# One pass for the attention scores on four row groups of the array, a new order of banks, and a transposed expert MLP

## The chip, the cores and the metric

One core of one Trainium2 chip. The metric is the device time in microseconds (us). Engines: PE is the matmul engine (PEld its weight loads), DVE, ACT and POOL are the vector, scalar and general engine, SP issues most DMAs. Results of matmuls land in PSUM, which has eight banks of 512 fp32 columns on 128 partitions.

## The reference

The input is x with 8 batches of 1024 tokens of 256 values. Per batch, with modulation vectors from the conditioning (ca, sa, ga, cb, sb, gb; ga and gb kept at least 0.25 in size):

```
h   = layernorm(x) * (1 + ca) + sa
v,p = ln(h) @ W_in;  q = ln_q(h) @ Wq + bq;  k = ln_k(h) @ Wk + bk      # 16 heads of 32
q,k = softmax over the 32 values of a head;  k smeared with the token before
a   = tril((q/s)(k/s)^T * mask);  o = (a / (rowsum(a) + eps)) @ v         # 8 heads decaying, 8 plain
x1  = x + ga * ln_out(silu(p) * o @ W_out)
h2  = layernorm(x1) * (1 + cb) + sb
w   = h2 @ router;  the 127 tokens with the largest w are gathered and go through:
      rmsnorm, q/k/v with rotary angles, softmax attention among them with the mask,
      @ wo, residual, rmsnorm, gelu(@ w1) @ w2, residual, times w;  the others keep h2
out = x1 + gb * that
```

## The kernel before

**Slots.** A slot is one tile of 128 tokens; a batch has eight (i = 0 to 7), and t = 8b + i. For the attention, each slot does the work of its tile, the next tile's key and query projections (t + 1), the tail of the tile before (output projection, the two layer norms, the store) and the first layer norm of tile t + 3. Attention runs as a chunked scan: the scores inside a tile are 16 matmuls of 32 rows, one per head, and what lies before the tile comes from a state of 32 x 32 per head (`Sc`), updated by 16 matmuls per slot (`u`, L877).

**The order is written out by hand.** Each engine has its own `slot_work`, a straight list of instructions and semaphore waits; an engine never goes past a wait. `after(eng, sem, n)` is a wait that says when a buffer or bank is free. On PE the list of a slot is: key projection of t + 1 into bank 1 with its bias (L736 to L746); query transposes into bank 2 (L838); smeared keys into bank 3 (L814, and L821 for i > 0); the two biases for v and p, the v and p projections into banks 4 and 5; scores of row groups 0 and 1 into banks 2 and 3 (L801); key transposes into bank 1 (L850); query projection of t + 1 into bank 0 and its bias; the z transposes of tile t + 2 (L729); denominators (L787); scores of row groups 2 and 3 into banks 2 and 3 once DVE has multiplied the first two away; the output projection of t - 1 into bank 1 (L793); `u` into bank 0; state (L884); gate transposes (L779); values (L894). A scores call is

```
for g in range(G):
    for r in (r0, r0 + 1):
        q = slice(QUAD * r, QUAD * (r + 1))
        mm = pe.matmul(ps[:, 2 + r % 2, g * P:(g + 1) * P], ksT[q, g, :], qT[q, g, :], start=True, stop=True)
```

**The expert part of batch b - 1 is spread over the slots of batch b.** It is cut into named parts (`ffn(b, part)`), and `PART_AT` gives each part a hook number h. Slot i has hooks 4i, 4i + 1, 4i + 2 and 4i + 3 on every engine, at a fixed place of its list: on PE 4i stands ahead of the scores, 4i + 1 ahead of the output projection, 4i + 2 ahead of the values and 4i + 3 behind them; on DVE 4i stands behind the first product of scores and mask (L1555), 4i + 1 behind the second (L1572), 4i + 2 behind the gated output `ogT` (L1464) and 4i + 3 in the next slot behind the shifted keys; on ACT 4i + 3 stands in the next slot ahead of the exponentials of the keys and `vp_out`, 4i behind `vp_out`, 4i + 2 ahead of `z_high`. On POOL 4i stands between the product `qz` (L576) and the product of gate and reciprocal (L582), for which PE's gate transposes wait, 4i + 1 behind that one and ahead of `xb` (L591) and the two powers for the tail's layer norms (L539, `rstd3` and `rstd4`), 4i + 3 at the start of the next slot. `rstd3` is waited for by `tail_d` on DVE (L1500), which stands ahead of the gated output of the slot.

The parts on which the text below draws: `rank0` to `least` (each of 8 columns of router values compared with all 1024, DVE L1641, ACT L1220 and L1222), `thr`, `place` (which token gets which of the 127 places, DVE L1659 to L1675), `index` (PE L921; POOL gathers the tokens, L628), `index2` (POOL gathers angles and mask rows, L637, L639), `norm`, `hn`, `qkv`, `rope`, `mask`, `scores0` and `scores1` (L964; ACT's exponentials L1243), `probs0` and `probs1` (transposes L980), `values` (L998), `foT` (transposes of the attention's result, L1004), `wo` (L1009), `w1` (L1021), `gT` (transposes of the gelu's result, L1027), `w2` (L1033; POOL scatters the rows, L648). All of them use banks 6 and 7.

Batch 0 has no expert part beside it, and that of batch 7 runs behind the last slot, part after part.

## Time and profile before

| | us |
|---|---|
| median of 3 runs | 1716.92 (1691.45, 1716.92, 1717.0) |
| profiled execution | 1702.06, its span 1700.3 |
| busy in the span: PE, PEld, DVE, ACT, POOL | 1463.7, 990.2, 1239.5, 671.7, 755.1 |
| mean granted clock of PE | 0.892 of full |

The profile is of one execution, on one core. The share of an engine is its busy time over the span. The clock of PE is granted in stretches at one of two levels, full (2.4 GHz) or half (1.2 GHz); the mean of 0.892 says how long it stood at either. The first 98 us prepare weights; then come 64 slots until about 1576 us, and the last expert part until 1700. In timelines a line gives the start, the time from the first start to the last end of a merged group, the engine, line, operation, tiles, shape and count; in brackets stands the engine's idle time before it and who ended it. Matmuls overlap, so the distance from one start to the next says more than a duration. An fp32 matmul shows as two records.

### The profile page before, as it was taken

What the parts mean: (1) busy time and instruction counts of PE and PEld (TensorE: products, weight loads), DVE (VectorE), ACT (ScalarE), POOL (GpSimd) and SP (SyncE); (2) the same over time, 40 slices, a digit from 0 to 9 for tenths busy, and PEclk for the clock granted to TensorE, in tenths of its full rate; (3) what the DMA queues carried; (4) which work ended last, traced back from release to release, by engine and by line L of the source; (5) the groups of instructions that cost most, each with busy time, mean ns of one, the idle gap of its engine ahead of it and who ended that gap; (6) DMA issues with size and microseconds to landing.
All of it is one profiled execution on the core that took longest, in us unless ns stands there. A gap on an engine that the chain in (4) does not pass through costs nothing. (4 is left out here: it accounts for less than half of the span.)

```text
span 1700.3 us, 42993 instructions
## 1 busy us (share of the span) xinstructions
PE 1463.7 (86%) x17176; PEld 990.2 (58%) x17176; DVE 1239.5 (73%) x3017; ACT 671.7 (40%) x1294; POOL 755.1 (44%) x1135
## 2 busy tenths in 40 slices
PE   4299998999989998999989999899989998999245
PEld 1156666676556665566656665566656665667133
DVE  5589889866988679876887669876897779865421
ACT  2343444343524345343533345344433445342121
POOL 3444554633554344633555244633555344633300
PEclk8599998989989898998989799998999999998556
DMA  6000011100111001100101001100101001100100
GB/s 202 30 8 23 27 39 36 43 23 12 48 20 43 14 23 39 38 28 11 48 17 46 11 23 42 37 27 14 48 18 46 14 22 41 35 16 8 28 14 3
DMA packets 66838, 53.67 MB, mean 32 GB/s; under 512 B 33040, under 2 KB 60336, under 8 KB 66640
## 3 DMA queue, kind: packets, MB, share of 16 engines
q1 hardware_dynamic: 41136, 44.29, 8.5%
q0 software_dynamic: 25504, 6.63, 2.3%
q8 instruction: 137, 2.24, 0.5%
q14 instruction: 61, 0.50, 0.1%
HBM read 32.26 MB, written 18.40 MB: 30 GB/s over the span
## 5 line engine op out<-in xcount | busy, mean ns | idle before, releaser
L539 POOL TENSOR_TENSOR rs<-mv,nhalf 128x1 f32<-128x1 f32 x192 | 109.5, 570 | 284.1 <-DVE mv L1382 283.8
L736 PE MATMUL ps<-Whl,zT 128*128 128x512 f16 x512 | 205.6, 402 | 34.2 <-DVE t L1486 17.8
L582 POOL TENSOR_TENSOR gate<-gate,rec 128x512 f32<-128x512 f32 x64 | 67.2, 1049 | 315.6 <-DVE rec L1457 315.4
L738 PE MATMUL ps<-Whl,zT 128*128 128x512 f16 x512 | 204.4, 399 | 0.0
L739 PE MATMUL ps<-Whl,zT 128*128 128x512 f16 x512 | 204.0, 398 | 0.0
L801 PE MATMUL ps<-qkt 32*128 32x128 f32 x2048 | 159.4, 294 | 0.1
L793 PE MATMUL ps<-Wo_s,ogT 128*128 128x256 f32 x512 | 155.2, 457 | 3.8 <-DVE ogT L1464 3.8
L801 PEld LDWEIGHTS ps<-qkt 32*128 32x128 f32 x2048 | 134.0, 196 | 15.7 <-issue 13.1
L1414 DVE TENSOR_REDUCE qk_max<-ps 128x16 f32<-128x512 f32 x128 | 87.6, 684 | 57.4 <-PE ps L746 57.4
L793 PEld LDWEIGHTS ps<-Wo_s,ogT 128*128 128x128 f32 x512 | 112.9, 228 | 27.5 <-DVE ogT L1464 4.0
L1134 ACT ACTIVATE qk_e<-qk_e,w_max 128x512 f32<-128x512 f32 x128 | 91.5, 714 | 87.4 <-DVE qk_e L1426 68.0
L1555 DVE TENSOR_TENSOR stage<-ps,mask 128x1024 f32<-128x1024 f32 x64 | 78.0, 1218 | 46.1 <-PE ps L801 45.6
L736 PEld LDWEIGHTS ps<-Whl,zT 128*128 128x128 f16 x512 | 51.7, 101 | 102.6 <-issue 67.5
L1124 ACT ACTIVATE z<-hbuf,z_shift,rs 128x256 f32<-128x256 f32 x64 | 38.4, 600 | 173.5 <-POOL z_shift L547 173.4
L739 PEld LDWEIGHTS ps<-Whl,zT 128*128 128x128 f16 x512 | 52.1, 102 | 67.2 <-issue 11.7
L576 POOL TENSOR_TENSOR qkt<-qkt 128x512 f32<-128x512 f32 x64 | 82.3, 1286 | 13.5 <-DVE qkt L1447 13.5
L1447 DVE TENSOR_TENSOR_SCAN qkt<-decay,qkt,ksd 128x128 f32<-128x128 f32 x112 | 63.9, 611 | 26.5 <-ACT ksd L1149 26.2
L746 PE MATMUL ps<-bias,ones_bf 32*128 32x512 bf16 x256 | 76.8, 395 | 2.7 <-DVE ogT L1464 2.7
L553 POOL TENSOR_TENSOR zhl<-z,zhl 128x256 f16<-128x256 f32 x64 | 43.3, 677 | 79.1 <-ACT zhl L1128 79.1
L738 PEld LDWEIGHTS ps<-Whl,zT 128*128 128x128 f16 x512 | 52.1, 102 | 44.7 <-issue 8.1
L894 PE MATMUL ps<-stage,v 128*32 128x128 f32 x2048 | 75.4, 292 | 0.0
L1572 DVE TENSOR_TENSOR stage<-ps,mask 128x1024 f32<-128x1024 f32 x64 | 74.7, 1167 | 0.8 <-PE ps L801 0.7
(329 smaller groups left out, 3469.5 us busy)
## 6 DMA issues: line engine op xcount, KB each, us to landing
xt<-in_L_attn_x_dram SPq DMA_DIRECT2D x64, 128.0 KB, 3.5
out_dram<-ob SPq DMA_DIRECT2D x64, 128.0 KB, 1.7
x_rows<-x SPq DMA_DIRECT2D x64, 128.0 KB, 2.5
mod_b<-mod_rows SPq DMA_DIRECT2D x8, 640.0 KB, 4.4
mod_f<-mod_rows SPq DMA_DIRECT2D x8, 384.0 KB, 5.2
Wf<-in_L_ffn_w_dram SPq DMA_DIRECT2D x2, 1024.0 KB, 8.7
mod_a<-mod_rows SPq DMA_DIRECT2D x8, 256.0 KB, 3.8
big<-in_L_wmod_dram SPq DMA_DIRECT2D x1, 1536.0 KB
```

Source lines behind the costliest of these rows:

```text
L539: pool.tensor_tensor(dst, src, nhalf[0:dst.shape[0], :], ALU.pow).then_inc(done, 1)
L576: pool.tensor_tensor(qz, zcum, qT, ALU.mult).then_inc(qz_ready, 1)
L736: pe.matmul(ps[:, bank, :], zT[:, i % 2, 0, c, :], Whl[:, 0, c, nn], start=(first and c == 0), stop=False)
L738: pe.matmul(ps[:, bank, :], zT[:, i % 2, 0, c, :], Whl[:, 1, c, nn], start=False, stop=False)
L739: mm = pe.matmul(ps[:, bank, :], zT[:, i % 2, 1, c, :], Whl[:, 0, c, nn], start=False, stop=(not first and c == DC - 1))
L746: return pe.matmul(ps[:, bank, :], ones_bf[rows, :], bias3[rows, E * n:E * (n + 1)], start=first, stop=not first)
L793: mm = pe.matmul(ps[:, 1, 0:D], ogT[:, c, :], Wo_s[:, c, :], start=(c == 0), stop=(c == EC - 1))
L801: mm = pe.matmul(ps[:, 2 + r % 2, g * P:(g + 1) * P], ksT[q, g, :], qT[q, g, :], start=True, stop=True)
L894: mm = pe.matmul(ps[q, 4, g * P:(g + 1) * P], v[:, 4 * g + r, :], probs[:, r, g, :], start=(i == 0 and g == 0), stop=True, skip_group_chec ...
L1134: act.activation(rows, rows, ACT.Exp, scale=w_max[:, n:n + 1]).then_inc((q_exp, k_exp)[n], 1)
L1414: step(dve.tensor_reduce(qk_max[:, n, :], ps[:, n, :].rearrange("p (h d) -> p h d", d=HD), AX, ALU.max))
L1555: dve.tensor_tensor(probs[:, 0:2].rearrange("p r g i -> p r (g i)"), ps[:, 2:4, :], mask[:, 0:2].rearrange("p r g i -> p r (g i)"), ALU.mu ...
```

## The change

Scores come in one pass. All 16 matmuls are issued with the row group innermost, so that four consecutive ones lie on the four groups of 32 rows, into banks 3, 4, 1 and 2. For that the banks change places: query transposes go to 3, smeared keys to 2, key transposes to 3, `u` to 2, the z transposes to 1 behind `u`, the output projection to 0. The scores now also wait for `v_ready` (bank 4) and the shifted keys (bank 1). The query's bias is put ahead of its projection, next to those of v and p; that place waits for `y_used` of two tiles before, as the key projection did until now. ACT copies v out as soon as the v half is projected (`v_out`) and the tanh of p follows behind hook 4i - 1 and the keys' exponentials (`p_out`). DVE does the second product ahead of hook 4i. PE takes hook 4i + 3 in the next slot behind the key projection instead of behind the values, and hook 4i + 1 behind the output projection instead of ahead of it.

In the expert part, the attention's values come out transposed: 32 column-tiled matmuls with 32 columns of weights, 16 for the values and 16 with ones for the denominators, so `foT` goes. The first MLP layer comes out transposed as well (16 pairs of weights and 127 tokens), so `gT` goes. Ranks are spread over three parts; all parts from `least` on move by one to three hooks, and ACT's exponentials become parts of their own (`exps0`, `exps1`).

```diff
+            def bias_q(t):
+                after(pe, q_shifted, t)
+                after(pe, y_used, t - 2)
+                put_bias(0, 0, True)
             def project_q(t, i):
                 pe.wait_ge(zT_ready, t + 1)
-                after(pe, q_shifted, t)
-                after(pe, u_ready, t - 1)
-                project(i, 0, 0, True)
-                put_bias(0, 0, False).then_inc(q_proj, 1)
+                project(i, 0, 0, False).then_inc(q_proj, 1)
             def bias_v_p(t):
                 after(pe, ogT_ready, t)
...
-                        q = slice(QUAD * r, QUAD * (r + 1))
-                        mm = pe.matmul(ps[:, 2 + r % 2, g * P:(g + 1) * P], ksT[q, g, :], qT[q, g, :],
-                                       start=True, stop=True)
-                return mm
-            def key_columns(par, rows, r, g):
-                return k_e[par][rows, HD * (4 * g + r):HD * (4 * g + r + 1)]
-            def smeared_keys(i):
+            score_bank = (3, 4, 1, 2)
+            def scores():
                 for g in range(G):
...
                 if more:
                     project_k(t + 1, i + 1)
                     bias_k()
+                if i > 0:
+                    hook(4 * i - 1)
                 pe.wait_ge(k_scaled, t + 1)
                 pe.wait_ge(q_exp, t + 1)
-                after(pe, probs_b, t)
+                after(pe, k_nat_ready, t)
                 for g in range(G):
-                    mm = pe.transpose(ps[:, 2, g * P:(g + 1) * P], q_e[:, g * P:(g + 1) * P], ident[:])
+                    mm = pe.transpose(ps[:, 3, g * P:(g + 1) * P], q_e[:, g * P:(g + 1) * P], ident[:])
                 mm.then_inc(qT_psum, 1)
+                after(pe, u_ready, t)
                 smeared_keys(i).then_inc(kT_psum, 1)
...
                 hook(4 * i)
+                pe.wait_ge(qT_ready, t + 1)
                 pe.wait_ge(ks_ready, t + 1)
-                pe.wait_ge(qT_ready, t + 1)
-                scores(0).then_inc(scores_a, 1)
                 pe.wait_ge(k_shifted, t + 2 if more else t + 1)
-                for g in range(G):
-                    mm = pe.transpose(ps[:, 1, g * P:(g + 1) * P], ksT[:, g, :], ident[:])
-                mm.then_inc(kb_psum, 1)
+                pe.wait_ge(v_ready, t + 1)
+                scores().then_inc(scores_done, 1)
                 if more:
                     project_q(t + 1, i + 1)
-                if not (last and i >= NT - 2):
-                    pe.wait_ge(v_ready, t + 1)
-                    z_transpose(t + 2)
                 denominators(t)
                 pe.wait_ge(probs_a, t + 1)
-                scores(2).then_inc(scores_b, 1)
+                for g in range(G):
+                    mm = pe.transpose(ps[:, 3, g * P:(g + 1) * P], ksT[:, g, :], ident[:])
+                mm.then_inc(kb_psum, 1)
+                if tail:
+                    pe.wait_ge(q_shifted, t + 2 if more else t + 1)
+                    output(t - 1)
+                hook(4 * i + 1)
                 pe.wait_ge(k_nat_ready, t + 1)
-                hook(4 * i + 1)
-                if tail:
-                    output(t - 1)
...
-                    pe.wait_ge(zT_ready, t + 3)
-                if i > 0:
-                    pe.wait_ge(qd_ready, t + 1)
-                    pe.wait_ge(state_ready, t)
-                pe.wait_ge(q_shifted, t + 2 if more else t + 1)
-                pe.wait_ge(v_ready, t + 1)
                 pe.wait_ge(vd_ready, t + 1)
+                pe.wait_ge(probs_b, t + 1)
                 for g in range(G):
                     for r in range(4):
                         q = slice(QUAD * r, QUAD * (r + 1))
                         val = v_dec[:, 4 * g + r, :] if g < 2 else v[:, 4 * g + r, :]
-                        mm = pe.matmul(ps[q, 0, g * HD:(g + 1) * HD], k_nat[:, g, q], val, start=True, stop=True)
+                        mm = pe.matmul(ps[q, 2, g * HD:(g + 1) * HD], k_nat[:, g, q], val, start=True, stop=True)
                 mm.then_inc(u_psum, 1)
+                if not (last and i >= NT - 2):
+                    z_transpose(t + 2, 1)
                 if i > 0:
+                    pe.wait_ge(qd_ready, t + 1)
+                    pe.wait_ge(state_ready, t)
                     for g in range(G):
...
                 hook(4 * i + 2)
-                pe.wait_ge(v_ready, t + 1)
-                pe.wait_ge(probs_b, t + 1)
                 for g in range(G):
                     for r in range(4):
                         q = slice(QUAD * r, QUAD * (r + 1))
                         mm = pe.matmul(ps[q, 4, g * P:(g + 1) * P], v[:, 4 * g + r, :], probs[:, r, g, :],
                                        start=(i == 0 and g == 0), stop=True, skip_group_check=True)
                 mm.then_inc(sums_ready, 1)
-                hook(4 * i + 3)
...
                     pe.wait_ge(s["a_used"], 2 * b + 2)
-                    for g in range(4):
-                        for r in range(4):
-                            h = 4 * g + r
-                            mm = pe.matmul(ps[kk, 7, h * FV:(h + 1) * FV], AT[kk, r, g, 0:K], vf[kk, h, :],
-                                           start=True, stop=True)
+                    for bank in (7, 6):
+                        for c in range(DC):
+                            for n in range(2):
+                                for r in range(4):
+                                    h, q = 8 * c + 2 * r + n, slice(QUAD * r, QUAD * (r + 1))
+                                    left = vf[kk, h // 2, 2 * FD * n:2 * FD * (n + 1)] if bank == 7 else ones_v[kk, n, :]
+                                    mm = pe.matmul(ps[q, bank, c * P:c * P + K], left, AT[kk, h % 4, h // 4, 0:K],
...
                     pe.wait_ge(s["hn2T_ready"], b + 1)
-                    for n in range(2):
+                    for n in range(FC):
                         for c in range(DC):
-                            mm = pe.matmul(ps[kk, 6 + n, :], hn2T[:, c, 0:K], Wf_1[:, c, 512 * n:512 * (n + 1)],
-                                           start=(c == 0), stop=(c == DC - 1))
+                            mm = pe.matmul(ps[:, 6 + n // 4, (n % 4) * P:(n % 4) * P + K],
+                                           Wf_1[:, c, n * P:(n + 1) * P], hn2T[:, c, 0:K], start=(c == 0),
+                                           stop=(c == DC - 1))
                     mm.then_inc(s["w1_psum"], 1)
...
                 act.wait_ge(qT_psum, t + 1)
-                after(act, scores_b, t)
+                after(act, scores_done, t)
                 after(act, qz_ready, t)
                 after(act, gateT_psum, t)
-                act.activation(qT, ps[:, 2, :].rearrange("p (g t) -> p g t", g=G), ACT.Copy).then_inc(qT_ready, 1)
+                act.activation(qT, ps[:, 3, :].rearrange("p (g t) -> p g t", g=G), ACT.Copy).then_inc(qT_ready, 1)
                 act.wait_ge(kT_psum, t + 1)
                 after(act, kb_psum, t)
                 after(act, zcum_ready, t)
-                act.activation(ksT, ps[:, 3, :].rearrange("p (g t) -> p g t", g=G), ACT.Copy).then_inc(ks_ready, 1)
+                act.activation(ksT, ps[:, 2, :].rearrange("p (g t) -> p g t", g=G), ACT.Copy).then_inc(ks_ready, 1)
                 shifted_keys(t)
+                v_out(t)
                 if i > 0:
                     hook(4 * i - 1)
                 if more:
                     exps(t + 1, 1, (i + 1) % 2)
-                vp_out(t)
...
                 act.wait_ge(kb_psum, t + 1)
                 after(act, u_psum, t)
-                act.activation(k_nat[:], ps[:, 1, :].rearrange("p (g t) -> p g t", g=G), ACT.Copy
+                act.activation(k_nat[:], ps[:, 3, :].rearrange("p (g t) -> p g t", g=G), ACT.Copy
                                ).then_inc(k_nat_ready, 1)
-                if not (last and i >= NT - 2):
-                    z_copy(t + 2, i)
-                hook(4 * i + 1)
                 if more:
                     exps(t + 1, 0, 0)
+                hook(4 * i + 1)
                 act.wait_ge(u_psum, t + 1)
                 after(act, state_ready, t)
-                act.activation(Uc[:], ps[:, 0, 0:G * HD].rearrange("p (g e) -> p g e", e=HD), ACT.Copy
+                act.activation(Uc[:], ps[:, 2, 0:G * HD].rearrange("p (g e) -> p g e", e=HD), ACT.Copy
                                ).then_inc(u_ready, 1)
+                if not (last and i >= NT - 2):
+                    z_copy(t + 2, i, 1)
                 act.wait_ge(gateT_psum, t + 1)
                 after(act, ogT_ready, t)
                 act.activation(gateT[:], ps[:, 5, :], ACT.Copy).then_inc(gateT_ready, 1)
...
-                dve.wait_ge(scores_a, t + 1)
+                dve.wait_ge(scores_done, t + 1)
                 after(dve, sums_ready, t)
-                dve.tensor_tensor(probs[:, 0:2].rearrange("p r g i -> p r (g i)"), ps[:, 2:4, :],
+                dve.tensor_tensor(probs[:, 0:2].rearrange("p r g i -> p r (g i)"), ps[:, 3:5, :],
                                   mask[:, 0:2].rearrange("p r g i -> p r (g i)"), ALU.mult).then_inc(probs_a, 1)
+                if more:
+                    softmax_a(t + 1, 0)
+                    sync()
+                    softmax_b(t + 1, 0, 0)
+                dve.tensor_tensor(probs[:, 2:4].rearrange("p r g i -> p r (g i)"), ps[:, 1:3, :],
+                                  mask[:, 2:4].rearrange("p r g i -> p r (g i)"), ALU.mult).then_inc(probs_b, 1)
                 hook(4 * i)
+                invert(t)
                 if more:
                     softmax_ka(t + 1, (i + 1) % 2)
-                    softmax_a(t + 1, 0)
                     sync()
                     softmax_kb()
-                    softmax_b(t + 1, 0, 0)
+                if ahead:
+                    ln_2a(b3, i3)
+                if more:
                     sync()
                     softmax_kc((i + 1) % 2)
-                if ahead:
-                    ln_2a(b3, i3)
-                invert(t)
-                dve.wait_ge(scores_b, t + 1)
-                after(dve, sums_ready, t)
-                dve.tensor_tensor(probs[:, 2:4].rearrange("p r g i -> p r (g i)"), ps[:, 2:4, :],
-                                  mask[:, 2:4].rearrange("p r g i -> p r (g i)"), ALU.mult).then_inc(probs_b, 1)
                 hook(4 * i + 1)
                 if tail:
                     tail_a(b1, i1)
...
-PART_AT = {3: ["wf"], 4: ["wbc"], 5: ["rank0"], 6: ["rank1"], 7: ["least"], 8: ["thr"], 9: ["place"], 10: ["index"],
-           12: ["index2"], 13: ["gathered"], 14: ["norm"], 15: ["hn"], 16: ["hnT"], 17: ["qkv"], 18: ["rope"], 19: ["mask"],
-           20: ["mask_sel", "scores0"], 21: ["scores1"], 22: ["probs0"], 23: ["probs1"], 24: ["values"],
-           25: ["foT", "plain", "wo", "hn2"], 26: ["hn2T"], 27: ["w1"], 28: ["with_y1", "gT"], 29: ["w2"]}
+PART_AT = {3: ["wf"], 4: ["wbc"], 5: ["rank0"], 6: ["rank1"], 7: ["rank2"], 8: ["least"], 9: ["thr"], 10: ["place"],
+           12: ["index"], 13: ["index2"], 14: ["gathered"], 15: ["norm"], 16: ["hn"], 17: ["hnT"], 18: ["qkv"], 19: ["rope"],
+           20: ["mask"], 21: ["mask_sel", "scores0"], 22: ["exps0", "scores1"], 23: ["exps1", "probs0"], 24: ["probs1"],
+           25: ["values"], 26: ["plain", "wo", "hn2"], 27: ["hn2T"], 28: ["w1"], 29: ["with_y1"], 30: ["w2"]}
 PARTS = [part for place in sorted(PART_AT) for part in PART_AT[place]]
```

## Rows read from the trace of the kernel before

**Rows 1.** The page, part 1: engine, busy us (share of span), instructions.

```profile
PE 1463.7 (86%) x17176; PEld 990.2 (58%) x17176; DVE 1239.5 (73%) x3017; ACT 671.7 (40%) x1294; POOL 755.1 (44%) x1135
```

**Rows 2.** Windows: slots 0 to 7 of one batch; then one more slot 6.

```profile
616.70:635.40 18.70, 17.58 (x192) 11.16 (x188) 15.31 (x37) 7.04 (x14) 10.65 (x18) 0.91 0.12 29
635.40:655.90 20.50, 18.12 (x264) 12.28 (x260) 19.41 (x45) 15.01 (x28) 9.66 (x15) 1.00 0.26 74
655.90:683.80 27.90, 25.21 (x273) 16.81 (x273) 24.52 (x72) 7.38 (x15) 10.15 (x17) 0.78 0.04 11
683.80:704.00 20.20, 18.09 (x256) 11.56 (x252) 14.64 (x39) 7.48 (x14) 17.59 (x20) 0.96 0.19 24
704.00:727.00 23.00, 21.20 (x275) 14.02 (x272) 21.56 (x56) 8.82 (x17) 11.71 (x20) 1.00 0.16 57
727.00:756.60 29.60, 27.03 (x317) 20.23 (x317) 20.00 (x43) 14.26 (x34) 10.66 (x19) 0.88 0.09 24
756.60:785.00 28.40, 27.93 (x301) 20.16 (x301) 18.56 (x46) 8.66 (x17) 8.92 (x14) 0.82 0.04 12
785.00:811.00 26.00, 25.17 (x288) 16.74 (x284) 15.37 (x36) 11.86 (x18) 11.06 (x15) 1.00 0.05 17
1334.10:1357.80 23.70, 23.18 (x300) 17.18 (x300) 16.41 (x39) 8.92 (x17) 9.06 (x15) 1.00 0.04 12
```

**Rows 3.** Timeline of PE in slot 3: start, us, engine, line, tile.

```profile
688.19 0.39 PE L746 MATMUL ps<-bias,ones_bf 32*128 32x512 bf16 x2
...
691.21 1.16 PE L801 MATMUL ps<-qkt 32*128 32x128 f32 x16
692.30 0.66 PE L850 MATMUL ps<-ident,qkt 128*128 128x128 f32 x4
...
694.18 0.39 PE L746 MATMUL ps<-bias,ones_bf 32*128 32x512 bf16 x1
694.50 0.40 PE L729 MATMUL ps<-ident,zhl 128*128 128x128 f16 x4
695.62 1.06 PE L787 MATMUL ps<-blocks,qkt 128*128 128x4 f32 x8 [0.72 <-POOL qkt L576]
...
697.69 1.99 PE L793 MATMUL ps<-Wo_s,ogT 128*128 128x256 f32 x8
...
703.03 1.08 PE L894 MATMUL ps<-stage,v 128*32 128x128 f32 x32
```

**Rows 4.** Lines by form, PE: the expert part's matmuls, eight batches together.

```profile
L998 PE MATMUL ps<-vf,big 127*127 127x17 f32 x256 | 35.2, 287 | 1.1 <-ACT big L1249 1.1
...
L1021 PE MATMUL ps<-Wf,hn2T 128*127 128x512 f32 x64 | 31.7, 641 | 0.5 <-ACT hn2T L1209 0.5
...
L934 PE MATMUL ps<-onehot,mrowT 128*127 128x127 f32 x128 | 17.2, 293 | 1.1 <-ACT mrowT L1209 1.1
...
L1027 PE MATMUL ps<-ident,big 127*128 127x127 f32 x64 | 8.7, 279 | 6.9 <-ACT big L1209 6.9
```

**Rows 5.** Timeline of POOL in slot 3.

```profile
695.76 2.62 POOL L637 DMA_INDIRECT trig<-trig_rows,idx_m  x1 [0.19 <-issue]
...
701.26 1.06 POOL L582 TENSOR_TENSOR gate<-gate,rec 128x512 f32<-128x512 f32 x1
...
703.51 0.54 POOL L539 TENSOR_TENSOR rs<-mv,nhalf 128x1 f32<-128x1 f32 x1
```

**Rows 6.** Timeline of DVE: the place part in slot 2, end of slot 3.

```profile
675.48 0.18 DVE L1659 COPY pre<-ps 128x32 f32<-128x32 f32 x1
...
678.37 1.65 DVE L1675 TENSOR_SCALAR onehot<-slot_f,slot 128x127 f32<-128x127 f32 x8
...
704.14 0.49 DVE L1500 SCALAR_TENSOR_TENSOR x<-t,rs,xb 128x256 f32<-128x256 f32 x1 [2.50 <-POOL rs L539]
```

**Rows 7.** Timeline of ACT in the part behind the last slot.

```profile
1649.02 2.44 ACT L1243 ACTIVATE big<-big,smx 127x127 f32<-127x127 f32 x8 [2.75 <-DVE smx L1741]
```

**Rows 8.** Timeline of PE in the same part.

```profile
1659.85 7.01 PE L998 MATMUL ps<-vf,big 127*127 127x17 f32 x32 [1.11 <-ACT big L1249]
```

117 lines of the change are left out of this document (54 added, 63 removed).

## The prediction

> **What bounds the kernel now.** I read the page first: PE is busy for 1463.7 of 1700.3 us, DVE for 1239.5, and nothing else comes near [rows 1]. That average hides who holds each slot, so the next view is the windows of one batch, slot by slot [rows 2]; the columns to compare are the length, PE's and DVE's busy time, and the clock. Slots 0, 3, 6 and 7 belong to PE. Slots 1 and 2 belong to DVE (19.4 of 20.5 and 24.5 of 27.9 us), and slot 4 nearly so (21.6 of 23.0). Slot 3 has a POOL of 17.6 in 20.2 us. The eight make 194.3 us. Slot 6 is 28.4 us at a mean clock of 0.82, and 23.7 us in a batch where the clock stayed full [rows 2]: half clock alone costs 4.7 us there. So three things must be followed: PE's work, the other engines' lists, and the clock.
>
> **Part 1, the scores in one pass.** From the start of one scores call to the next line's start is 1.09 us (691.21 to 692.30), and the second call takes as long (696.60, between the denominators and 697.69) [rows 3]. A call has 16 records on two row groups, so two records share a step of about 0.11 us. That four can share one is not shown for row groups; the nearest row is the values, 32 records on four column groups in 1.0 us [rows 3]. Bounds: nothing gained, if pairs still follow each other; 1.09 us at best. I take 1.09, since row groups that already pair without loss use separate rows of the array and now separate banks.
>
> **Part 2, the query's bias.** Standing alone it costs the turn into 32 rows and out again: 694.18 to 694.50 is 0.32 us for one matmul, and about 0.1 more before it [rows 3]. Beside the two others it costs next to nothing, as those two already take no more than one does. Minus 0.4, less 0.1 because the z transposes now stand between two tiled groups (bounds 0 and 0.3). Together: minus 1.4 us of PE per slot.
>
> **Part 3, the expert part on PE, per batch.** The values fall from 35.2/8 = 4.4 us (256 records with 127 columns of weights, 17 columns of data) [rows 4] to 64 records at the rate of the attention's values, 1.0 us for 32 [rows 3]: 2.0 us, so minus 2.4. The eight transposes of `gT` go, minus 8.7/8 = 1.1, and their wait, minus 6.9/8 = 0.9; the two of `foT`, at the same rate, minus 0.3 [rows 4]. The MLP layer goes from 31.7/8 = 4.0 us to 32 records of 127 columns; such records cost 17.2/128 = 0.134 us each, half clock included [rows 4], so 4.3: plus 0.3 (bounds minus 0.4 and plus 1). DVE's reciprocal is over 254 values instead of 16, a few tenths beside PE's work; if that cover is gone it is 0.3 us. PE thus loses 8 x 1.4 + 4.4 = about 16 us per batch; it does not all come out.
>
> **Part 4, what moves.** Here I follow the lists slot by slot, at full clock.
> - Slots 1 and 2, DVE's: 43.9 us busy of 48.4 [rows 2]. `place` leaves slot 2 for DVE's list of slot 3, 4.5 us (675.48 to the end of the eight one-hots) [rows 6]. The floor is 39.4; I take 40. Price of the spread ranks: ACT now has a compare and a square ahead of slot 2's tanh, for which DVE's gate waits, which then is late for the denominators. Minus 8.4.
> - Slot 3: the gather of the tokens now stands on POOL between `qz` and the gate product, and waits for an index that DVE writes only after its second product. Two gathers took 695.76 to 701.26, 2.75 us each [rows 5]. PE's gate transposes then wait some 2.5 us. PE also gets the index matmuls. From 20.2 to 22.
> - Slot 4: the other two gathers (5.5 us) fall behind the gate product and ahead of `xb` and `rstd3`. Already before, DVE stood 2.50 us for `rstd3` at 704.14, after POOL's power at 703.51 [rows 5, 6]. Now it is ready some 5 us after PE has ended slot 3. Queued behind it on DVE: `tail_d` to the gated output, over 2 us more. PE needs that for the biases of v and p, which it reaches about 4 us into a slot (688.19, in a slot from 683.80, partly at half clock) [rows 2, 3]: 4 us of waiting. The power of `norm` also stands at the head of POOL's slot, ahead of `qz`, and waits for DVE: some 3 us at the denominators. From 23.0 to 27.5.
> - Slot 5: `rope` in, `probs0` out (both eight transposes), minus 1.4, and the scores' half no longer waits for a copy behind the key transposes. From 29.6 to 26.5.
> - Slot 6: clean 23.7 [rows 2]; minus 1.4, 2.4 and 0.3, plus `probs0`, eight transposes like those of `gT`, 1.1, and `exps1`: 2.44 us of ACT [rows 7] ahead of a copy for which PE waits in `probs1`, with DVE's `scores1` ahead of `probs0`, together about 4. To 25.
> - Slot 7: 26.0 - 1.4 - 2.0 + 0.3 = 22.9; `hn2T` stands behind the key projection alone, but its source on DVE is behind the gated output and three short parts: plus 3, with its own transposes. To 26.
> - Slot 0: the scatter, until now ahead of `xb`, delays `qz` instead. From 18.7 to 16.5.
>
> Sum 16.5 + 40 + 22 + 27.5 + 26.5 + 25 + 26 = 183.5, minus 10.8. That is at full clock. Before, half clock cost 4.7 us in slot 6 alone; after, the small-data values are gone, but PE stands idle for about 4 us in slot 4 and 3 us in three other places, and its clock was half after such stands before (slot 2, 0.78) [rows 2]. I put 6 us on it (bounds 0 and 12). Per batch minus 4.5.
>
> SP issues the same DMAs in the same order. The setup has three small memsets more on POOL, under a load of weights: nothing, 1 us if uncovered.
>
> **The sum**, against the profiled execution of 1702 us: batch 0 without expert part, 8 x 1.4 = minus 11; seven batches at minus 4.5 = minus 32; the part behind the last slot: the values took 7.01 us at half clock [rows 8], now about 3.7, with `foT` and its copy 4 less, `gT` 2 less, the MLP layer 1 more = minus 5. Total minus 48: **1655 us** (1702 - 48 = 1654). The median of the runs, 1717, lies 15 above the profiled execution, the lowest 11 below; I make no allowance for that, so against the median it is 3.6% less.
>
> **A rule against the change.** DVE reads all scores in two products per slot, and its load does not fall: 15.3 us busy even in slot 0 with PE at 17.6 [rows 2]. PE's 17.6 goes to 16.2, so DVE is just covered. The Trainium skill, TensorEngine Tiling (Array Packing), Performance Considerations, says that tiling speeds up the matmuls but not the emptying of PSUM, which may become the bottleneck. By that rule, part 1 would be worth nothing; it is the third case below. The trace agrees for slots 1, 2 and 4.
>
> **The cases.**
> - As summed, 1655, chance 0.45.
> - The waits of part 4 overlap each other and the clock stays up: minus 10.8 per batch, 1702 - 76 - 11 - 5 = 1610. For it: the clean slot 6. Chance 0.22.
> - DVE holds every slot: batch 0 gains nothing, and the seven others 2 us each from `place` being spread: 1702 - 14 - 5 = 1683. For it: DVE's 15.3 us plus the 1 to 2 us it always stands for PE or ACT. Against: slots 6 and 7 have 10 us of room [rows 2]. Chance 0.18.
> - Four row groups do not run side by side: 64 x 1.09 = 70 back, of which the PE-held slots, five of eight, count: 1655 + 44 = 1699. Chance 0.05.
> - Slower: the gathers hold slots 3 and 4. If the token gather, its wait and the two others are all in line with PE (8.3 us of gathers instead of the 2.5 that cost before), and PE comes out of each stand at half clock, so that the v, p and query projections take 4 us more, a batch is 183.5 + 6 + 5 + 4 = 198.5 to 202. With 202: 1702 + 54 - 16 = 1740. It decides from about 4 us more than I put into slots 3 and 4. Against it: PE waits there for 7 us in my sum already. Chance 0.10.
>
> **Range and chances.** From 1600, a little under the second case, to 1708, over the third and fourth; outside are the slow case and the far side of the fast one. A measurement of this kernel tells about 2% from no change, that is 1683 to 1751 against the median of 1717. Faster: the second case and most of the first, 0.62. The same: the third and fourth, the upper side of the first and a little of the last, 0.30. Slower 0.08.
>
> **What would show it.** In the timeline of PE: one scores call of 32 records in 1.1 us, not 2.0; the bias of the query beside two others; values of the expert part in 2 us. In the windows: slots 1 and 2 together at 40; slot 4 longer than before, with DVE waiting over 5 us for POOL's `rs` in the waits; POOL's gate product late in slot 3. In the chain of waits of slot 7, `hn2T` waiting for DVE. The prediction is wrong if slots 3 and 4 keep their 43.2 us (then it is too slow by 40), or if the mean clock leaves 0.89 by more than 0.03.

## The result

The changed kernel takes 1695.4 us in the median of its runs (1688.2 to 1704.8) against 1712.4 us (1691.5 to 1717.0) before: a ratio of 0.993, 95% interval 0.9905 to 0.9954. The profiled executions stand 6.8 us apart, 1693.5 against 1700.3 us of span. The forecast was 48 us. The sign is right, the size is not: 0.7% is well under the 2% from which the prediction would call it a change. The ratio is formed from the means of the fast runs alone, those within 1.5% of the fastest of the same kernel, so it is not quite the quotient of the two medians.

The page and the windows of one batch, slot by slot, against [rows 1] and [rows 2]. Columns of a window: from:to, length, busy time and records of PE, PEld, DVE, ACT and POOL, granted clock of PE, share and GB/s of DMA.

```profile
span 1693.5 us, 43647 instructions
PE 1356.9 (80%) x17544; PEld 911.3 (54%) x17544; DVE 1304.0 (77%) x3017; ACT 660.8 (39%) x1286; POOL 771.1 (46%) x1138
```

```profile
612.30:629.90 17.60, 15.97 (x193) 10.29 (x190) 15.61 (x34) 7.36 (x14) 10.86 (x14) 0.90 0.10 25
629.90:646.80 16.90, 16.67 (x265) 11.19 (x262) 15.73 (x33) 10.80 (x20) 9.28 (x14) 1.00 0.28 88
646.80:670.50 23.70, 18.83 (x260) 11.74 (x257) 23.01 (x57) 11.43 (x23) 10.92 (x17) 0.93 0.04 13
670.50:693.60 23.10, 18.70 (x273) 12.61 (x270) 21.18 (x63) 7.03 (x14) 13.83 (x16) 0.97 0.07 15
693.60:724.60 31.00, 23.53 (x264) 14.89 (x262) 20.62 (x54) 8.31 (x18) 16.78 (x26) 0.80 0.20 47
724.60:749.10 24.50, 22.80 (x320) 16.95 (x316) 19.40 (x39) 10.91 (x24) 8.96 (x12) 1.00 0.09 24
749.10:777.30 28.20, 23.79 (x341) 16.61 (x338) 20.81 (x42) 12.02 (x26) 10.27 (x16) 0.88 0.05 16
777.30:806.90 29.60, 24.98 (x307) 18.41 (x304) 21.04 (x51) 11.34 (x18) 11.96 (x20) 0.88 0.06 20
```

PE lost 107 us of busy time and the span lost 7. DVE gained 64 us with the same 3017 instructions. Slots 0, 1, 2 and 5 are shorter than before, slots 3, 4 and 7 longer.

One batch can mislead, since the clock falls in different slots from batch to batch. So the table below has means over the seven batches with expert part beside them (s7 over the first six, as the very last slot has no key projection). A slot runs from what PE does right behind the values to the same point of the next slot, in all kernels; in those with the old attention hook 4i + 3 (`w1` for one) thus counts to the slot behind, as it does in the changed kernel by its place. "Batch 0" is slots 1 to 7 of it, "seven" the 56 slots behind. All are in us and of one execution each.

| kernel | s0 | s1 | s2 | s3 | s4 | s5 | s6 | s7 | batch 0 | seven |
|---|---|---|---|---|---|---|---|---|---|---|
| before | 17.8 | 20.5 | 27.0 | 19.9 | 23.5 | 29.7 | 27.7 | 26.1 | 133.1 | 1344.6 |
| changed | 17.2 | 17.1 | 24.0 | 22.5 | 30.4 | 24.5 | 27.2 | 29.3 | 136.9 | 1340.5 |
| e1 attention alone | 17.6 | 20.0 | 31.0 | 18.9 | 23.3 | 28.4 | 27.0 | 27.5 | 137.8 | 1355.9 |
| e2 expert part alone | 17.8 | 20.5 | 25.2 | 20.6 | 24.1 | 29.7 | 23.7 | 29.0 | 132.5 | 1335.2 |
| e3 old places | 17.6 | 18.1 | 32.4 | 19.3 | 23.9 | 25.0 | 26.0 | 29.1 | 139.2 | 1339.8 |
| e5 scores in pairs | 16.5 | 17.6 | 25.1 | 23.6 | 30.6 | 25.1 | 27.9 | 31.1 | 136.5 | 1374.3 |
| e8 MLP late | 15.5 | 18.1 | 23.7 | 23.2 | 30.8 | 24.5 | 25.6 | 26.9 | 136.9 | 1317.5 |
| e12 three mends | 16.1 | 17.5 | 24.0 | 23.0 | 28.6 | 24.5 | 26.7 | 26.5 | 135.3 | 1308.5 |
| e14 same, old attention | 16.2 | 19.2 | 22.7 | 21.3 | 31.1 | 26.3 | 25.8 | 25.8 | 134.7 | 1319.7 |

The terms of the sum on PE are there. In the timeline (start, us, engine, line, tile) one scores call of 32 records takes 1.11 us to the next line, and the expert part's 64 records for values and denominators 1.9 us from the first start to the last end, against 1.09 us for 16 records of scores [rows 3] and 4.4 us for the values [rows 4]:

```profile
770.95 1.07 PE L1003 MATMUL ps<-big,vf 127*32 127x127 f32 x32
771.84 1.05 PE L1003 MATMUL ps<-big,ones_v 127*32 127x127 f32 x32
...
813.20 1.17 PE L806 MATMUL ps<-qkt 32*128 32x128 f32 x32
814.31 0.39 PE L737 MATMUL ps<-Whl,zT 128*128 128x512 f16 x1
```

The waits are new. At the turn from slot 3 to slot 4 POOL issues two gathers (L639, L641) between the gate product and the power that DVE needs (L541). DVE stands 5.75 us for it, the gated output is late for PE's v and p biases (L747), and the denominators (L790) stand 4.69 us more, for POOL's products of q and key sums (L578). In the mean over the batches these two waits are 3.2 and 3.5 us. Timelines of POOL, of DVE and of PE (in brackets the idle time before and who ended it):

```profile
691.42 2.58 POOL L639 DMA_INDIRECT trig<-trig_rows,idx_m  x1 [0.18 <-issue]
694.31 2.55 POOL L641 DMA_INDIRECT mrow<-_ffn_attention_mask_dram,idx_m  x1 [0.30 <-issue]
696.88 0.75 POOL L593 TENSOR_TENSOR xb<-xt,mod_b 128x256 f32<-128x256 f32 x1
697.57 0.58 POOL L541 TENSOR_TENSOR rs<-mv,nhalf 128x1 f32<-128x1 f32 x1
```

```profile
698.24 0.48 DVE L1494 SCALAR_TENSOR_TENSOR x<-t,rs,xb 128x256 f32<-128x256 f32 x1 [5.75 <-POOL rs L541]
```

```profile
700.62 0.39 PE L747 MATMUL ps<-bias,ones_bf 32*128 32x512 bf16 x2 [2.04 <-DVE ogT L1458]
...
711.71 1.87 PE L790 MATMUL ps<-blocks,qkt 128*128 128x4 f32 x8 [4.69 <-POOL qkt L578]
```

In slot 7 PE stands 4.39 us for the normalized input of the MLP and comes out at half clock: the smeared keys (L819) take 1.94 us against 1.08 in a slot at full clock.

```profile
783.47 0.68 PE L1015 MATMUL ps<-ident,hn 127*128 127x127 f32 x2 [4.39 <-DVE hn L1751]
783.95 1.06 PE L845 MATMUL ps<-ident,qk_e 128*128 128x128 f32 x4
784.93 1.94 PE L819 MATMUL ps<-stage,qk_e 128*32 128x128 f32 x32
```

Batch 0, where no expert work stands beside the slots, became longer. PE reaches the denominators sooner and waits for DVE's gate there, and again for DVE's shifted queries (L796), because the output product now uses the query's bank. The lines are of slots 1 and 2; before, these had waits of 0.7 and 1.8 us for the gate and none for the output. In slot 5 (the last line) the scores also stand for ACT's copy of v, for which they did not wait before. Summed over slots 1 to 7 of batch 0, PE waits for 14.7 us, against 4.9 us before. First the kernel before, then the changed one:

```profile
109.30 1.03 PE L787 MATMUL ps<-blocks,qkt 128*128 128x4 f32 x8 [0.74 <-DVE gate L1471]
130.10 1.03 PE L787 MATMUL ps<-blocks,qkt 128*128 128x4 f32 x8 [1.78 <-DVE gate L1471]
```

```profile
105.88 1.03 PE L790 MATMUL ps<-blocks,qkt 128*128 128x4 f32 x8 [1.75 <-DVE gate L1465]
108.24 3.62 PE L796 MATMUL ps<-Wo_s,ogT 128*128 128x256 f32 x8 [0.67 <-DVE qk_e L1420]
127.28 1.02 PE L790 MATMUL ps<-blocks,qkt 128*128 128x4 f32 x8 [2.90 <-DVE gate L1465]
129.65 3.78 PE L796 MATMUL ps<-Wo_s,ogT 128*128 128x256 f32 x8 [0.67 <-DVE qk_e L1420]
...
183.21 1.84 PE L806 MATMUL ps<-qkt 32*128 32x128 f32 x32 [2.45 <-ACT v L1135]
```

### The profile page after: what moved, and what is told of

Same layout as the page of the kernel before. It is cut to its first block and busy times, and to the rows that moved or that the text cites. A ratio compares the mean times of both kernels' runs of the same rounds, so it can differ in the third digit from the quotient of the medians.

```text
span 1693.5 us, 43647 instructions
## 1 busy us (share of the span) xinstructions
PE 1356.9 (80%) x17544; PEld 911.3 (54%) x17544; DVE 1304.0 (77%) x3017; ACT 660.8 (39%) x1286; POOL 771.1 (46%) x1138
## 5 line engine op out<-in xcount | busy, mean ns | idle before, releaser
L541 POOL TENSOR_TENSOR rs<-mv,nhalf 128x1 f32<-128x1 f32 x192 | 110.1, 573 | 321.0 <-DVE mv L1376 320.8
L737 PE MATMUL ps<-Whl,zT 128*128 128x512 f16 x512 | 210.3, 411 | 16.2 <-POOL stage L536 9.2
L739 PE MATMUL ps<-Whl,zT 128*128 128x512 f16 x512 | 208.1, 406 | 0.0
L740 PE MATMUL ps<-Whl,zT 128*128 128x512 f16 x512 | 206.5, 403 | 0.0
L796 PE MATMUL ps<-Wo_s,ogT 128*128 128x256 f32 x512 | 154.3, 454 | 10.8 <-DVE qk_e L1420 9.1
L1174 ACT ACTIVATE k_nat<-ps 128x512 f32<-128x512 f32 x64 | 38.2, 597 | 272.6 <-PE ps L866 272.6
L796 PEld LDWEIGHTS ps<-Wo_s,ogT 128*128 128x128 f32 x512 | 112.2, 230 | 37.5 <-DVE qk_e L1420 19.0
L790 PE MATMUL ps<-blocks,qkt 128*128 128x4 f32 x512 | 71.3, 262 | 51.9 <-POOL qkt L578 46.4
L790 PEld LDWEIGHTS ps<-blocks,qkt 128*128 128x128 f32 x512 | 70.9, 209 | 75.2 <-POOL qkt L578 65.3
L1549 DVE TENSOR_TENSOR stage<-ps,mask 128x1024 f32<-128x1024 f32 x64 | 78.0, 1218 | 38.2 <-PE ps L806 38.2
L737 PEld LDWEIGHTS ps<-Whl,zT 128*128 128x128 f16 x512 | 52.0, 102 | 99.0 <-issue 59.7
L1130 ACT ACTIVATE qk_e<-qk_e,w_max 128x512 f32<-128x512 f32 x128 | 91.4, 714 | 28.6 <-DVE qk_e L1416 21.9
L806 PE MATMUL ps<-qkt 32*128 32x128 f32 x2048 | 83.9, 305 | 22.7 <-DVE qk_e L1416 18.8
L578 POOL TENSOR_TENSOR qkt<-qkt 128x512 f32<-128x512 f32 x64 | 81.9, 1280 | 26.9 <-DVE qkt L1441 26.9
L806 PEld LDWEIGHTS ps<-qkt 32*128 32x128 f32 x2048 | 71.0, 206 | 41.0 <-issue 39.6
L740 PEld LDWEIGHTS ps<-Whl,zT 128*128 128x128 f16 x512 | 53.1, 104 | 69.9 <-issue 16.6
L747 PE MATMUL ps<-bias,ones_bf 32*128 32x512 bf16 x256 | 57.6, 405 | 31.5 <-DVE ogT L1458 31.5
L1441 DVE TENSOR_TENSOR_SCAN qkt<-decay,qkt,ksd 128x128 f32<-128x128 f32 x112 | 65.6, 627 | 21.3 <-ACT ksd L1148 21.1
```

The costliest lines, as they stand in the source:

```text
L541: pool.tensor_tensor(dst, src, nhalf[0:dst.shape[0], :], ALU.pow).then_inc(done, 1)
L578: pool.tensor_tensor(qz, zcum, qT, ALU.mult).then_inc(qz_ready, 1)
L737: pe.matmul(ps[:, bank, :], zT[:, i % 2, 0, c, :], Whl[:, 0, c, nn], start=(first and c == 0), stop=False)
L739: pe.matmul(ps[:, bank, :], zT[:, i % 2, 0, c, :], Whl[:, 1, c, nn], start=False, stop=False)
L740: mm = pe.matmul(ps[:, bank, :], zT[:, i % 2, 1, c, :], Whl[:, 0, c, nn], start=False, stop=(not first and c == DC - 1))
L790: mm = pe.matmul(ps[:, 5, 4 * g:4 * (g + 1)], qz[:, g, :], blocks[:], start=True, stop=True)
```

## The experiments

Ratios are against the kernel before on the same chip, with 95% intervals; the changed kernel's is 0.993 (0.9905 to 0.9954). "Span" is that of the profiled execution, 1693.5 us for the changed kernel. Unless said otherwise, an edit is made in the changed kernel. The expectations give times in us, but the kernel before itself had medians from 1701 to 1712 us on the chips of these runs, so the ratio says more than the time, and the runs of one group (e1 to e4, e5 to e8, e9 to e11, e12 to e15, e16 to e18) were made on one chip each and can be compared directly.

### e1 and e2: the change in two halves

e1 is the kernel before with the new banks, scores and order of the attention and nothing else. e2 is the kernel before with the new values, layouts and MLP layer of the expert part, at the old places.

> The attention part of the change (one pass of scores, new banks, new order) on the old expert part at its old places, with its extra transposes. Theory A (the batch is set by waits for the lists of VectorE and POOL, and the work taken off TensorE lands in these waits): 1690 to 1705 us, clean slots 0 and 1 about 1 us shorter than before, the slots with expert parts about as long as before. Theory B (the one pass and the new order are worth what the prediction gave them, 1.4 us of TensorE in each of 64 slots, and only the new places of the expert part spoil it): 1640 to 1660 us.

Measured: ratio 1.010 (1.0068 to 1.0131), span 1716.4. Both theories missed: the attention part alone costs 16 us.

> The old attention with the new expert values and MLP layer (no transposes of the output and of the MLP's values), at the old places. Theory A (waits set the batch): 1700 to 1712 us. Theory B (its 4.4 us of TensorE in each of 8 batches come off whole): 1675 to 1690 us. Theory C (the two copies for the values' layout and the wider reciprocal make the chain behind it longer): 1712 to 1725 us.

Measured: ratio 0.9924 (0.9887 to 0.9961), span 1683.1: a gain of 17 us, in theory B's range, though half of what the prediction gave this part (7 x 4.4 and 5 in the tail, 36 us). The halves sum to minus 1 us, where the whole gave minus 7. Both halves stand at the old places, so the whole to compare with is e3, at minus 4 us: the halves add up as well as such runs can tell. At these places the attention part, from which the prediction took most, brought nothing. Its loss is in batch 0 (+4.7 us) and in slot 2 (27.0 to 31.0), where PE waits longer for two small expert steps of DVE:

```profile
861.42 0.32 PE L910 MATMUL ps<-ident,thr 128*128 128x128 f32 x1 [3.87 <-DVE thr L1654]
...
875.82 3.57 PE L921 MATMUL ps<-tok_f,onehot 128*127 128x1 f32 x16 [3.77 <-DVE onehot L1679]
```

Before, the same two waits of this batch were 2.5 and 1.7 us. In the mean over the batches PE's waits inside slot 2 sum to 7.9 us in e1 and to 3.5 before: 4.4 us more, where the forecast of PE's saving was 1.4.

### e3: the old places

```
...
-7: ["rank2"], 8: ["least"], 9: ["thr"], 10: ["place"], 12: ["index"], 13: ["index2"], 14: ["gathered"], 15: ["norm"], ...
+7: ["rank2", "least"], 8: ["thr"], 9: ["place"], 10: ["index"], 12: ["index2"], 13: ["gathered"], 14: ["norm"], ...
```

> The changed kernel with the expert part's steps at the places that they have in the kernel before (one place earlier from the ranks on). Theory A (the new places put waits for the gathers and for the MLP into slots 4 and 7): 1675 to 1690 us, slot 4 near 27 us in place of 30, slot 7 near 26 in place of 29. Theory B (places matter little, the lists of VectorE are full): within 5 us of 1695. Theory C (the old places fit the new order worse, since the gathers then land late): 1705 to 1725 us.

Measured: ratio 0.9976 (0.9948 to 1.0005), span 1696.7: theory B in sum, for another reason. Slot 4 does fall, 30.4 to 23.9, and slot 3 by 3.2; slot 2 grows from 24.0 to 32.4, and slot 7 stays at 29.1. The new places moved some 9 us from slot 2 to slots 3 and 4; they did not create or remove them.

### e4 and e18: what POOL beside it costs DVE

```
-                invert(t)            # reciprocal of the denominators, ahead of softmax_ka
...
                     softmax_kc((i + 1) % 2)
+                invert(t)
```

> The changed kernel with the reciprocal of the denominators back behind the k scale on VectorE, as before the change, so that POOL's gate product no longer runs beside VectorE's k scale. Theory A (the product beside it is what makes the k scale 1.10 us in place of 0.68 and the statistics 0.72 in place of 0.48): these fall back to 0.68 and 0.48, VectorE's busy time falls by some 30 to 40 us, and the time falls by 10 to 30 us, to 1665 to 1685. Theory B (the gate is then late for its transpose, which TensorE reaches earlier than before): VectorE's rows shrink as in A, but TensorE waits for the gate by 1 to 2 us a slot, and the time is 1700 to 1740. Theory C (the lengths do not come from POOL beside them): the rows stay at 1.10 and 0.72.

Measured: ratio 1.0002 (0.9973 to 1.0031), span 1697.7. The groups by line (busy, mean ns of one | idle time before), changed kernel first, e4 second:

```profile
L1432 DVE TENSOR_TENSOR qk_e<-qk_e,k_rec 128x512 f32<-128x512 f32 x64 | 70.5, 1102 | 2.2
L1391 DVE SCALAR_TENSOR_TENSOR hbuf<-xt,mv,mod_a 128x256 f32<-128x256 f32 x64 | 48.1, 752 | 14.0 <-POOL rs L541 12.2 <-DMA mod_a<-mod_rows 1.8
L1395 DVE SCALAR_TENSOR_TENSOR hbuf<-hbuf,rs,mod_a 128x256 f32<-128x256 f32 x64 | 35.5, 554 | 2.2
```

```profile
L1432 DVE TENSOR_TENSOR qk_e<-qk_e,k_rec 128x512 f32<-128x512 f32 x64 | 47.8, 747 | 2.2
L1391 DVE SCALAR_TENSOR_TENSOR hbuf<-xt,mv,mod_a 128x256 f32<-128x256 f32 x64 | 25.8, 402 | 13.8 <-POOL rs L541 12.2 <-DMA mod_a<-mod_rows 1.5
L1395 DVE SCALAR_TENSOR_TENSOR hbuf<-hbuf,rs,mod_a 128x256 f32<-128x256 f32 x64 | 45.6, 713 | 2.2
```

The first two durations fall as theory A said, and DVE's busy time with them (1304.0 to 1277.7 us): these rows, 46.9 and 30.7 us before the change, hold 41 of DVE's extra 64 us. The third goes up, as the gate product now stands beside that step in some slots. Another 12 us of the 64 are the wider reciprocal of the expert part (L1738, 8 x 1.75 us, where `frd` took 2.0 us in all). The records also say which product of POOL does it. In the changed kernel the k scale takes 1100 ns in the 53 slots in which `xb` (L593, right behind the gate product) runs beside it, and in e4, with nothing of POOL beside it, 692 ns; the first normalization step takes 723 ns beside the gate product, 485 ns in the three slots of the changed kernel without a product of POOL beside it, and 403 ns in e4. The time does not fall, as theory B said: PE now waits for POOL's gate in slots 0, 1 and 7 too, 0.5 to 0.7 us in the mean, and for 2.5 us in slot 3 (1.7 in the changed kernel).

e18 makes the same move in the version with two mends (e15, below).

> The version with two mends (1666) with the reciprocal of the denominators behind the k scale, where POOL's gate product does not run beside it. Theory A (VectorE's 25 us less of busy time shorten slots 1 to 3, since the denominators now come late anyway): 5 to 15 us below 1666. Theory B (the gate is late for its transpose in every slot, 0.7 to 2.4 us): 1666 to 1685.

Measured: ratio 0.9959 (0.993 to 0.9987), span 1685.7 against 1662.6 for e15: theory B by the ratios, 16 us above e15. The slower DVE is real and is the cheaper of the two.

### e5: what four row groups are worth

```
-                for g in range(G):
-                    for r in range(4):
+                for g, r in [(g, r0 + n) for r0 in (0, 2) for g in range(G) for n in range(2)]:
```

> The changed kernel with the 16 score products of a slot issued as two passes of two row groups, one right after the other, at the same place and into the same banks. Theory A (four row groups side by side save 1.1 us of TensorE, and where VectorE or POOL sets the slot it is lost in a wait): the last score record ends 1.0 to 1.2 us later in every slot, the slots that wait for nothing (2 to 3 of a batch) lengthen by 1 us, the others by less, and the time is 15 to 40 us above the changed kernel: 1710 to 1735. Theory B (TensorE holds every slot): 1.1 us x 64 = 70 us more, 1765. Theory C (four row groups are no faster than two): within 5 us of 1695.

Measured: ratio 1.0146 (1.0103 to 1.0189), 31.6 us above the changed kernel in the median and 37.9 in span; the profiled execution was the slowest of six, 6 us above their median. The time is in theory A's range, but the call is only 0.55 us longer by its record, not 1.0:

```profile
847.82 1.72 PE L806 MATMUL ps<-qkt 32*128 32x128 f32 x32
```

In the seven batches it costs 33.8 us in this execution, 0.60 us a slot, or 0.5 if its 6 us are taken off, so there it is paid about in full, also in slots in which PE waits: in slot 6 it still waits for 4.2 us and the slot is 0.8 us longer, since what it waits for there, ACT's exponentials in the main, starts from PE's own scores. The largest growth, in slots 2, 3 and 7, comes with a lower granted clock (0.84 in slot 3, against 0.92). In batch 0 it costs nothing (136.5 against 136.9), as there PE's waits shrink, from 14.7 to 11.3 us. And of the 1.07 us that the pass saves against two separate calls, only half comes from the four row groups; the other half comes from having one call.

### e6: the denominators later

```
-                denominators(t)      # behind project_q
...
                 mm.then_inc(kb_psum, 1)
+                denominators(t)
```

> The changed kernel with the four products of the denominators behind the transposes of k, no longer between the q projection and them. Theory A (the short order has brought them ahead of VectorE's gate and POOL's q times key sums, and their wait of 0.7 to 4.7 us is one of the new ones): the waits of this line shrink by 1 to 1.5 us a time, slots 1 to 5 of batch 0 shorten by about 1 us each, the time falls by 5 to 20 us to 1675 to 1690. Theory B (the wait is for a late list, and the transposes or the output products just wait in its stead): within 5 us of 1695.

Measured: ratio 0.9926 (0.9894 to 0.9958), span 1688.0. The median, 1688.4 us, lies in theory A's range, but it can't be told from the changed kernel by the ratio (0.993), and the batch 0 slots did not shorten by 1 us each (1.5 us in all): the wait went to the transposes of k, for DVE's masked scores. That is theory B.

```profile
106.92 0.65 PE L865 MATMUL ps<-ident,qkt 128*128 128x128 f32 x4 [2.80 <-DVE stage L1549]
...
128.34 0.66 PE L865 MATMUL ps<-ident,qkt 128*128 128x128 f32 x4 [3.99 <-DVE stage L1549]
```

### e7, e9, e10, e11: moving the gathers, and what came late

e7 takes the two gathers of index rows out of slot 3: rotation rows to the middle of slot 4, mask rows to its end. e9 puts the mask rows at the end of slot 3 and the rotation rows in the middle of slot 4. e10 adds to e9 the moves of e6 and e8. e11 is e10's expert part with the old attention, without e6's move.

> The changed kernel with POOL's gathers of the rotation rows and of the mask rows moved out of slot 3 to the middle of slot 4 and to its end; nothing else moves. Theory A (the two gathers, 5.5 us of POOL ahead of the powers that VectorE waits for 5.75 us at the end of slot 3, are what makes slot 4 30 us): slots 3 and 4 together fall from 53 us by 4 to 6 us, 7 times, to a time of 1655 to 1670. Theory B (the wait moves to the next list): less than 2 us a batch, 1685 to 1695.

Measured: ratio 1.0794 (1.0749 to 1.0839). The stall left and slots 3 and 4 fell together from 52.9 to 48.0 us, as theory A said, but slot 5 rose to 46.5, which neither theory had. The timeline of PE there and the issue rows (median us from issue to landing):

```profile
995.80 1.95 PE L935 MATMUL ps<-ident,mrow 127*128 127x127 f32 x8 [20.22 <-DMA mrow<-_ffn_attention_mask_dram,idx_m]
```

```profile
trig<-trig_rows,idx_m POOLq DMA_INDIRECT x1, 5.5
mrow<-_ffn_attention_mask_dram,idx_m POOLq DMA_INDIRECT x1, 26.7
```

> The changed kernel with the gather of the mask rows moved from the middle to the end of slot 3 on POOL, behind the power of the gathered rows, and that of the rotation rows to the middle of slot 4. The mask rows took 26.7 us from issue to landing where they were issued at the end of slot 4, and were waited for 20.2 us in slot 5. Theory A (issued some 12 us before slot 4's end they land before slot 5 asks for them, and POOL has no gather ahead of the powers of slot 3): no wait for the mask rows, slots 3 and 4 together 47 to 49 us in place of 53, the time 1655 to 1670. Theory B (the mask rows are again late by 2 to 6 us and take it all back): 1685 to 1710.

Measured: ratio 1.0173 (1.0136 to 1.021), neither theory. The mask rows were in time. The rotation rows, issued behind them on the same queue, were not; they now took 18.9 us, and DVE's rotation, and PE behind it, stood for them:

```profile
938.36 1.96 PE L964 MATMUL ps<-ident,qk_pad 127*128 127x127 f32 x8 [7.18 <-DVE qk_pad L1726]
```

```profile
936.23 0.69 DVE L1718 TENSOR_TENSOR rA<-ps,trig 127x512 f32<-127x512 f32 x1 [6.01 <-DMA trig<-trig_rows,idx_m]
```

```profile
mrow<-_ffn_attention_mask_dram,idx_m POOLq DMA_INDIRECT x8, 26.5
trig<-trig_rows,idx_m POOLq DMA_INDIRECT x8, 18.9
```

> The changed kernel with three mends at once: the denominators behind the transposes of k, the gathers as in the run before, the MLP's transposes and w1 one place later. Theory A (the waits that the three remove are separate): the gains of the three single runs add up, about 7 + 23 + 25 to 35 us below the changed kernel, 1630 to 1645. Theory B (one bound behind them all, VectorE's list): 1655 to 1672, no lower than the best single one.

> The old attention (scores in two passes, old banks, old order) with the new expert part, its new places and the mends of the gathers and of the MLP. It shows what the attention part of the change is worth once the waits of the expert part are out of the way. Theory A (it is worth what its TensorE time says, less the waits left: 3 to 6 us a batch): 1655 to 1680, that is 20 to 40 us above the three mends. Theory B (it is worth nothing, or costs): within 10 us of the three mends, or below.

Measured: e10 1.0034 (1.0012 to 1.0057), e11 1.011 (1.0075 to 1.0144). The first is slower than both its theories had it, and 12 us in the medians lie between the two, less than e11's theory A had and more than its B. Both have the same late rows, so neither says anything on the sum of the mends. Their difference is of use: the new attention, with e6's move, is 0.8% faster than the old one there, and no run of e10 is as slow as the fastest of e11 (1712.3 to 1724.1 against 1725.5 to 1737.0 us).

### e8 and e15: the MLP's steps later

```
...
-26: ["plain", "wo", "hn2"], 27: ["hn2T"], 28: ["w1"], 29: ["with_y1"], 30: ["w2"]
+26: ["wo", "plain", "hn2"], 28: ["hn2T"], 29: ["w1", "with_y1"], 30: ["w2"]
```

> The changed kernel with the output product ahead of the row-free sums on VectorE at the end of slot 6, the transposes of the MLP's input one place later in slot 7, and w1 one place later with the last sums. Theory A (TensorE's wait of 4.4 us for hn2 in slot 7 is for VectorE's list and is covered by the v and p projections when the transposes come behind them): slot 7 falls from 29.3 to 25 or 26 us, with its stretch of half clock gone, 7 times, to 1670 to 1680. Theory B (VectorE's list of the slot is what ends last, and the wait comes back as one for the gate or the products with v): 1690 to 1700.

Measured: ratio 0.9835 (0.9797 to 0.9872), span 1670.4: theory A, 23 us below the changed kernel, the largest gain of a single edit. Slot 7 falls from 29.3 to 26.9 us, slots 6 and 0 fall by 1.6 us each, and slot 1 grows by 1.1. The transposes no longer wait; 1.91 us of wait remain, at the scores, and half clock behind it has not gone as the theory had it (1.92 us for the scores' records, 1.17 at full clock):

```profile
965.62 0.38 PE L1015 MATMUL ps<-ident,hn 127*128 127x127 f32 x2
967.91 1.92 PE L806 MATMUL ps<-qkt 32*128 32x128 f32 x32 [1.91 <-DVE qk_e L1416]
```

e15 has this and e6's move.

> The changed kernel with two mends, no gather moved: denominators behind the transposes of k, and the MLP's steps one place later. Theory A (the two waits are separate): 7 + 23 us below the changed kernel, 1660 to 1670. Theory B (what the one frees, the other had as well): 1670 to 1677, as the MLP's mend alone.

Measured: ratio 0.9866 (0.9794 to 0.9939), span 1662.6. The ratio says no more than e8's; the span is 8 us lower. That the two add up is not settled.

### e12, e13, e14: the gathers in order, and the old attention at the same places

e12 is e15 with the mask rows' gather at the end of slot 3, behind the rotation rows', which stay. e13 has both at the end of slot 3. e14 is e12 with the old attention.

> The changed kernel with the denominators behind the transposes of k, the MLP's steps one place later, and of the gathers only that of the mask rows moved, from the middle of slot 3 to its end; the rotation rows stay ahead of them in the queue. Theory A (POOL's 2.6 us less ahead of the powers of slot 3, no gather late): no wait of 1 us or more for DMA or for the rotated q and k in slot 5, slots 3 and 4 together 50 to 51 us, 5 to 20 us below the version with two mends (e15), 1640 to 1658. Theory B (the queue or the q times key sums of slot 4 take it back): equal to e15 within 5 us.

> As the run before, but both gathers at the end of slot 3, rotation rows first. Theory A (what counts is POOL ahead of the powers of slot 3): slots 3 and 4 together 48 to 49 us, 10 us below e12. Theory B (POOL's 5.5 us now stand ahead of the key products of slot 4, for which the denominators wait): the wait in slot 4 is 5 us or more, and the time is that of e12 or up to 15 us above it.

Measured: e12 0.9843 (0.9757 to 0.9929), e13 0.9856 (0.9775 to 0.9937), spans 1669.2 and 1664.7: by the time both theories B, no gain over e15. In e12 DVE's stall for the power is 2.9 us in place of 5.8, and in e13 it is gone (0.2), yet slot 4 is 28.6 and 28.3 us, against 29.6 in e15. e12's trace says what PE waits for instead, DVE's first product of scores and mask. The scores are ready at 880, but DVE works without a break from 878.72 to that product, 3 us of it on `norm` (L1697 to L1708):

```profile
886.09 1.11 PE L870 MATMUL ps<-ident,qkt 128*128 128x128 f32 x4 [4.62 <-DVE stage L1554]
```

```profile
878.72 0.48 DVE L1697 SCALAR_TENSOR_TENSOR fj<-x1s,fmv,mod_f 127x256 f32<-127x256 f32 x1 [0.32 <-POOL frs L541]
...
884.83 1.21 DVE L1554 TENSOR_TENSOR stage<-ps,mask 128x1024 f32<-128x1024 f32 x1
```

The gathers count too. e10 differs from e13 in one thing, the rotation rows' gather, which stands in the middle of slot 4 in place of the turn between the slots: slot 4 is 25.1 us in e10 and 28.3 in e13, at a granted clock of 0.89 and 0.83, but then the rows come late and slot 5 gives it all back. In e3, where `norm` and both gathers stand a hook earlier, slot 4 is 23.9 us and slot 2 pays. So at least two things hold slot 4, POOL's gathers at its start and `norm` ahead of DVE's product. The part of `norm` is read from the trace, not shown by a run: moving it wasn't tried by itself.

> The old attention with the expert part, places, gathers and MLP steps of e12. Theory A (the attention part gains where nothing else holds the slot): 15 to 35 us above e12, slots 0, 1 and 7 longer by 1 to 2 us each and the slots of batch 0 not. Theory B (it gains nothing even then): within 5 us of e12. Theory C (it costs, as it did alone on the old places): 5 to 15 us below e12.

Measured: ratio 0.9958 (0.9914 to 1.0002), span 1676.7, against e12's 0.9843 and 1669.2. e14 has neither the new attention nor e6's move, which belongs to it. The windows of slot 4 in both, e12 first:

```profile
870.20:899.70 29.50, 23.30 (x267) 14.92 (x264) 21.39 (x54) 8.35 (x18) 17.74 (x26) 0.83 0.19 44
```

```profile
875.20:907.00 31.80, 24.18 (x266) 16.09 (x263) 24.25 (x60) 8.87 (x19) 17.14 (x28) 0.84 0.19 44
```

The intervals overlap, as few runs of the kernel before stand behind both, but the runs themselves do not: 1657.3 to 1670.9 us for e12, 1678.4 to 1694.9 for e14 on the same chip, with medians of 1664.3 and 1689.2. The spans, 8 us apart, are of e12's slowest and e14's fastest run. With e10 against e11 the sign is the same twice: at these places the new attention is worth some 25 us by the medians and 20 by the ratios, no longer a loss. That is theory A in the time; of the slots it named only slot 1 is longer without it. With it slots 1, 4 and 5 are shorter by 1.7 to 2.5 us, slots 2 and 3 longer by 1.3 and 1.7, and batch 0 is no shorter.

### e16 and e17: 5.7 us a batch off DVE alone

```
-  dve.tensor_scalar(w_junk2, w_bc, wf[:, c:c + 1], None, ALU.is_gt, ALU.add, ...
+  dve.tensor_scalar(w_junk2[:, 0:64], w_bc[:, 0:64], wf[:, c:c + 1], None, ALU.is_gt, ALU.add, ...
```

> The kernel before with VectorE's five rank counts of a batch over 64 scores in place of 1024, so that the ranks are not those of the reference; about 1.1 us off each, 5.7 us a batch, off VectorE alone (they stand in slots 1 and 2). Theory A (VectorE's list holds slots 1 to 3 of the changed kernel and only slot 2 of this one): slots 1 to 4 together, 91.5 us, fall by 2 to 4 us, the time by 15 to 30 us. Theory B (both kernels are held alike): the same fall as in e17. Theory C (TensorE holds them): under 5 us in all.

> The changed kernel with the same short rank counts, 5.7 us a batch off VectorE alone. Theory A: slots 1 to 4 together, 94.8 us, fall by 4 to 6 us, the time by 30 to 45 us, to 1650 to 1665; the fall is larger than in e16. Theory B (what holds them is POOL and its gathers): only the stall for POOL's power grows, and the time falls by under 10 us. Theory C (TensorE holds them): under 5 us.

Both leave out most of the comparisons, so that other tokens are gathered than in the reference; they only tell what DVE's time in slots 1 and 2 is worth. Measured: e16 0.9792 (0.9737 to 0.9846), span 1662.2, 38 us less; e17 0.9845 (0.9797 to 0.9893), span 1675.0, 18.5 us less. Theory A had the order the wrong way round. In the kernel before the seven batches give back 34.4 us of the 40 that DVE is spared (7 x 5.7), in slots 1 and 2; the rest of the 38 is in the setup, which the edit doesn't touch. The changed one gives back half, 21.0 us in the seven batches, 18.5 of them in slot 2. Slots 1 and 2 of e16:

```profile
798.80:816.80 18.00, 18.00 (x264) 12.25 (x260) 16.79 (x45) 12.65 (x24) 9.67 (x15) 1.00 0.25 82
816.80:839.90 23.10, 20.34 (x277) 14.28 (x273) 21.99 (x70) 9.69 (x20) 10.57 (x18) 0.97 0.04 13
```

Slot 1 was 20.5 us with PE busy for 18.12 [rows 2]; now it is 18.0, PE's own time. The changed kernel's slot 1 is at PE's time already, 16.67 of 16.90 us.

## Why the prediction was right and wrong

**PE's costs, parts 1 to 3: right.** Scores 1.11 us, values 1.9 (2.0 forecast), biases beside each other. Where nothing waits, the forecast of 1.4 us a slot nearly holds: slot 6 of batch 0 and the first slot of batch 1 went from 17.16 and 15.86 us to 16.03 and 14.52, that is 1.1 and 1.3 less, and PE's busy time in slot 1 fell from 18.12 to 16.67 us at full clock both times. That four row groups gain nothing is refuted by e5, but they give 0.55 us of the 1.09, the joined call the rest, which the prediction's reason (separate rows, separate banks) doesn't cover. DVE's reciprocal was mis-sized without harm: 1.75 us in place of a few tenths, and PE waits 0.1 us for what follows it.

The miss of 41 us by spans is made of these:

- **Batch 0, minus 11 forecast, plus 3.8 measured: 15 us.** The step that failed is "batch 0 without expert part, 8 x 1.4". It counts PE's saving whole in slots whose end hangs on DVE's and POOL's lists. The case "DVE holds every slot" said that batch 0 gains nothing, and e5 shows it by taking half of the gain back at no cost. The added loss is in the waits of L790 (9.1 us in the seven slots, 4.8 before), of L796 (3.2 us, none before) and of the scores for v (2.45 us, once); in slot 7 PE stood 1.4 us for POOL and went on at half clock, 18.9 us in place of 17.2.
- **The base: 15 us.** The forecast of 189.8 us for a batch was compared with the one batch in [rows 2], 194.3 us. (The prediction's own terms, minus 10.8 and plus 6, make minus 4.8 and not minus 4.5.) The mean over the seven is 1344.6/7 = 192.1. Of the minus 4.5 per batch, half was never there. This is an error of reading, not of mechanism: one batch was taken for the mean, although [rows 2] showed that slot 6 alone varies by 4.7.
- **The batch itself, 189.8 forecast, 1340.5/7 = 191.5 measured: 12 us.** Slot by slot, at the clock that was granted: slots 1 and 2 41.1 (40 forecast), slot 3 22.5 (22), slot 5 24.5 (26.5), slot 0 17.2 (16.5), slot 6 27.2, and 25.2 where the clock stayed full (25). Right to 2 us or a little more each. Slot 4 is 30.4 (27.5) and slot 7 29.3 (26). The stall of over 5 us for POOL's power in slot 4 and the late `hn2T` in slot 7 came as said. In slot 4 PE's waits even sum to what was forecast, 3.2 + 3.5 us against 4 + 3; in slot 7 it stands 4.4 us, where 3 us had been put. What was mis-sized besides is the half clock behind the waits. The forecast put 6 us per batch on the clock, as a lump over slots at full clock; the slots came out about 8 us above these, and slots 4 and 7 stand at a mean of 0.82 and 0.92.
- The setup and the tail gave 3.3 and 3.2 us, where 5 were forecast for the tail alone. The setup's part says nothing of the change: the setup took 98.2 us in the kernel before and 94.5 in e16, which has the same one.

**The rule on emptying PSUM.** DVE's list is a bound, as the second case of no gain said; e16 shows that it already was one before the change. By that case the time was to be 1683; by the sum 1655. It came out above both. It is nearest to the fourth case, 1699, but that is chance: its reason, that four row groups do not run side by side, is what e5 refutes. The Trainium skill, TensorEngine Tiling (Array Packing), Performance Considerations, warns that emptying PSUM may be the bottleneck once matmuls are tiled, and batch 0 agrees in part: PE has 1.1 us a slot less to do, and the seven slots take 3.8 us more, with 5.5 us of waiting for DVE's gate, which reads PSUM, and 3.6 us for POOL's products besides. Much of DVE's list does not empty PSUM, so its length, and not only the emptying, is the bound.

**The slower case.** Gathers in line with PE were priced at 1740. Slot 4 went that way by 3 us more than the sum had. The gathers have a part in it (e10 against e13, 3.2 us of slot 4), but moving them within slot 3 gained nothing (e12, e13). Of the prediction's two signs of being wrong neither showed: slots 3 and 4 went from 43.4 to 52.9 us and the mean clock stayed at 0.889. Neither looked at batch 0, where the largest term failed.

**A better version.** Four versions beat the kernel before by 1.3 to 1.7% (e8, e12, e13, e15), none of them surely by 2%; e8 also has its whole interval below that of the changed kernel. It is the simplest of them: one line of places. Its 23 us are more than half of the 41 that were missing. What the change lacked was not speed on PE but a place for `hn2T` behind work that doesn't depend on it.

**What stays open.** How much of slot 4's 28 to 30 us `norm` is worth, in the versions with the new places where the rows come in time, and whether it fits elsewhere. Whether e6's move is worth anything on top of e8's. And the size of what the attention part gives at the new places: 12 us in one pair of versions, 20 to 25 in the other.

## What to carry to other kernels

Before a saving on the busiest engine is multiplied by the number of stages, sort the stages: only those pay whose end hangs on it, because it waits for nothing there or for a chain that it starts itself. Shortening its list brings it earlier to every step that another engine feeds, so an order written out by hand has to be looked at again. Take the mean over all repeats as the base, never the one that is drawn in detail. Before moving a gather, look up how long it takes from issue to landing and what stands in its queue behind it.

## What the hardware showed

- A gather of 127 mask rows took 26.2 to 27.3 us from issue to landing in every version. One of the small rotation rows took 5.5 to 7.0 us ahead of it, and 18.9 to 19.4 us when issued behind it on POOL's queue (e9, e10, e11).
- With one of POOL's products of SBUF tiles beside them, DVE's SBUF-to-SBUF operations took longer: the k scale 1100 ns beside `xb` (128x256) and 692 without, the first normalization step 723 ns beside the gate product (128x512), and 403 (e4) to 485 ns (three slots of the changed kernel) without. The second one, 485 ns with nothing of POOL beside it, took 1120 ns beside the gate product in the changed kernel.
- The 32 score records took 1.17 us on four row groups in turn, and 1.72 us as two passes of pairs, one right behind the other in one call. To the next line that is 1.11 and 1.65 us. Two separate calls of 16 had taken 1.09 us each [rows 3]. By these an estimate is that a call has some 0.25 us of its own, besides its records.
- A wait at the first instruction of a slot counts to the slot before it when windows are cut at starts: they gave slot 1 of the kernel before as 18.1 us of PE in 20.5, and its 2.4 us of wait stood at the key projection of slot 2.
